# Latent attention on one core: token transposes ahead of the context products, scores one slot later in two pairs, expert choice placed sooner

**Trace summary.** How to read it: one execution, slowest core, us unless ns; L and a number is a source line. 1 busy time by engine, 2 the same in 40 slices (tenths; PEclk the granted TensorE clock), 3 DMA queues, 4 the chain that set the end, 5 groups by cost and what they waited for, 6 DMA issues and landing times. The chain is left out here.

```text
span 1581.7 us, 80271 instructions
## 1 busy us (share of the span) xinstructions
PE 1519.9 (96%) x32004; PEld 1290.4 (82%) x32004; DVE 1213.7 (77%) x3509; ACT 917.0 (58%) x2620; POOL 681.7 (43%) x1076
## 2 busy tenths in 40 slices
PE   7999999999999999999999999999999999999795
PEld 5787888797777877787878786899999999999574
DVE  7898888686777777777777775688888888888654
ACT  5887888544555555555455554666666666666241
POOL 4668766322333333333333332344444444444346
PEclk9999999999999999999999999999999999999897
DMA  4214222121221000010111010212222121212331
GB/s 115 67 50 132 77 61 63 45 60 47 57 58 30 27 27 27 27 29 27 30 30 30 27 28 26 55 46 66 56 52 63 45 63 45 65 48 58 100 100 32
DMA packets 157680, 82.73 MB, mean 52 GB/s; under 512 B 17641, under 2 KB 153115, under 8 KB 157568
## 3 DMA queue, kind: packets, MB, share of 16 engines
q1 hardware_dynamic: 154800, 77.68, 18.3%
q0 software_dynamic: 2048, 3.15, 0.6%
q10 hardware_dynamic: 720, 0.33, 0.1%
HBM read 61.03 MB, written 21.27 MB: 52 GB/s over the span
## 5 line engine op out<-in xcount | busy, mean ns | idle before, releaser
L1534 PE MATMUL bank<-diff_xT,diff_w_score 128*32 128x128 f32 x8192 | 249.3, 273 | 1.7 <-DVE diff_z L1767 0.9
L1534 PEld LDWEIGHTS bank<-diff_xT,diff_w_score 128*32 128x32 f32 x8192 | 219.2, 110 | 28.4 <-issue 13.1
L1662 ACT ACTIVATE diff_keys<-bank 128x512 f32<-128x512 f32 x256 | 152.5, 596 | 147.4 <-PE bank L1534 147.4
L2141 ACT ACTIVATE lat_prob<-bank,lat_neg_max 128x128 f32<-128x128 f32 x512 | 181.1, 367 | 95.0 <-DVE lat_neg_max L2296 93.1
L1852 POOL TENSOR_TENSOR diff_prob<-diff_prob,diff_inv_sum 128x512 f32<-128x512 f32 x64 | 67.2, 1050 | 336.6 <-DVE diff_inv_sum L1755 336.6
L2358 POOL TENSOR_TENSOR lat_prob<-lat_prob,lat_inv_sum 128x512 f32<-128x512 f32 x128 | 133.6, 1044 | 147.7 <-DVE lat_inv_sum L2278 146.8
L2064 PE MATMUL bank<-lat_catT,lat_query 128*128 128x128 f32 x1024 | 139.4, 279 | 2.3 <-ACT lat_query L2152 2.1
L2032 PE MATMUL bank<-lat_catT,lat_w_score 128*128 128x128 f32 x1024 | 137.9, 278 | 3.2 <-issue 2.6
L2052 PE MATMUL bank<-lat_w_vo,lat_ctxT 128*128 128x128 f32 x1024 | 130.3, 275 | 1.1 <-ACT lat_ctxT L2164 1.1
L2032 PEld LDWEIGHTS bank<-lat_catT,lat_w_score 128*128 128x128 f32 x1024 | 124.4, 192 | 4.9 <-issue 3.9
L2064 PEld LDWEIGHTS bank<-lat_catT,lat_query 128*128 128x128 f32 x1024 | 124.4, 192 | 4.7 <-ACT lat_query L2152 3.7
(11 more groups left out here) (274 smaller groups left out, 3635.4 us busy)
## 6 DMA issues: line engine op xcount, KB each, us to landing
lat_c_rep<-cat SPq DMA_DIRECT2D x128, 128.0 KB
stage<-low_y SPq DMA_DIRECT2D x64, 64.0 KB, 1.6
diff_x_rep<-stage SPq DMA_DIRECT2D x128, 32.0 KB, 1.7
lat_c_t<-cat SPq DMA_DIRECT2D x32, 128.0 KB, 2.1
exp_w<-in_L_ffn_w_dram SPq DMA_DIRECT2D x16, 256.0 KB
expert_rows<-latw_zeros SPq DMA_DIRECT2D x4, 548.0 KB, 6.1
exp_rows<-expert_rows SPq DMA_DIRECT2D x8, 274.0 KB
low_x_t<-in_x_dram SPq DMA_DIRECT2D x32, 64.0 KB, 1.9
```

The costliest lines, as they stand in the source:

```text
L1534: last = nc.tensor.matmul(ring[(k + d) % 2][at, j * P:(j + 1) * P], w_score[:, H1 * (k // 2) + HS * d + 4 * (k % 2) + j, at], xT[:, :], st ...
L1662: nc.scalar.activation(keys[:, k // 2, 4 * (k % 2):4 * (k % 2) + 4, :].rearrange("p h t -> p (h t)"), ring[(k + d) % 2][:, :], ACT.Copy).t ...
L2141: last = nc.scalar.activation(prob[:, q, m, :], ps_s[q][:, m * T:(m + 1) * T], ACT.Exp, bias=neg_max[:, q, m:m + 1], accum_out=row_sum[:, ...
```

**Starting point.**

| what | value |
|---|---|
| median of three executions | 1582.58 us |
| the profiled execution, its own time | 1583.49 us |
| its span in the trace | 1581.7 us |
| TensorE (PE) busy over the span | 1519.9 us (96%) |
| VectorE (DVE), ScalarE (ACT), GpSimd (POOL) busy | 1213.7, 917.0, 681.7 us |
| PE busy from 1200 to 1250 us, in the loop over pairs | 49.78 of 50 us |
| the same: DVE, ACT, POOL | 41.37, 31.76, 22.09 us |
| PE busy from 1450 to 1500 us, where the pairs drain | 39.45 of 50 us |

**Reference program.**

```
# latent attention: x here is the 64-token context, latents the decoder's tokens
xn, ln_lat = layer_norm(x, g1, b1), layer_norm(latents, g2, b2)
q = ln_lat @ Wq
k, v = split(concatenate([xn, ln_lat], axis=1) @ Wkv, 2)      # 128 tokens per sequence
weight = softmax(where(mask, einsum('bhld,bhnd->bhln', q*scale, k*scale), neg))
x = layernorm(x_dec + einsum('bhln,bhnd->bhld', weight, v).reshape(b, l, H*D) @ Wout)
# experts: one per token by argmax, place in the expert by a running count
gate, idx = max(softmax(x @ router_w)), argmax(...)
pos = cumsum(one_hot(idx)) - 1                                # dropped if pos >= 512
h = relu(expert_inputs @ w1 + b1);  out = h @ w2 + b2         # 512 hidden features
x = layernorm(x + gate * out)
```

**Modification.** On TensorE the transposes of the next pair's tokens are issued ahead of the context products instead of behind them, with the same wait for step 3 of the expert choice. In the first two pairs the scores of a slot are issued behind the queries of the next slot, and slot 8 issues two slots' scores. VectorE makes the expert choice (steps 1 to 5) in slot 2 right behind the transpose of the probabilities instead of at the end of the slot; in the two pairs after the last it stays in slot 1. In the expert stage the transposes of the second expert's rows, and the copy of them, come in the middle of the first expert's hidden products instead of ahead of them.

```diff
+        def behind(i):
+            return isinstance(i, int) and i < 2
@@ tensor, pair(i, par), slot c, n = 4 * i + c
                         queries(n, c, par)
                         if isinstance(i, int) and i == 0:
                             core.keep_busy(ps_c[3], 3)
+                        if isinstance(i, int) and n == 1:
+                            pe.wait_ge(latent.vo_copied, 4)
+                        if behind(i) and n > 0 or isinstance(i, int) and n == 8:
+                            if c == 0:
+                                scores(n - 1, i - 1, 3, 1 - par)
+                            else:
+                                scores(n - 1, i, c - 1, par)
...
+                    if c == 3 and live(i) and live(i + 1):
+                        if live(i - 3):
+                            pe.wait_ge(step_done, STEPS * (i - 3) + 3)
+                        transpose_cat(i + 1)
                     if c == 3 and live(i - 1):
                         pe.wait_ge(rep_loaded, 64 * i)
                         pe.wait_ge(pT_done, 4 * i)
                         wait(pe, z_done, i - 1)
                         contexts(i - 1, 1 - par, 0)
                         contexts(i - 1, 1 - par, 1)
-                    if c == 3 and live(i) and live(i + 1):
-                        if live(i - 3):
-                            pe.wait_ge(step_done, STEPS * (i - 3) + 3)
-                        transpose_cat(i + 1)
-                    if live(i):
-                        if isinstance(i, int) and n == 0:
-                            pe.wait_ge(latent.vo_copied, 4)
+                    if live(i) and not behind(i):
                         scores(n, i, c, par)
@@ vector, pair(i, par)
                         nc.vector.transpose(probT[...], prob[...]).then_inc(pT_done, 1)
+                    if c == 2 and live(i - 3) and not (last(i, 1) or last(i, 2)):
+                        choose_expert(i, par)
                     if live(i) if c > 0 else live(i - 1):
                         dve.wait_ge(exp_done, n)
...
-                    if c == (1 if last(i, 1) or last(i, 2) else 2) and live(i - 3):
+                    if c == 1 and (last(i, 1) or last(i, 2)) and live(i - 3):
                         choose_expert(i, par)
@@ Experts.tensor, hidden(e)
             for t in range(NT):
+                if e == 0 and t == 2:
+                    transpose_rows(1)
...
         for e in range(E):
-            if e + 1 < E:
+            if 0 < e < E - 1:
                 transpose_rows(e + 1)
@@ Experts.scalar
         for e in range(E):
-            if e + 1 < E:
+            if 0 < e < E - 1:
                 take_rows(e + 1)
             wait(act, self.out_done, NR * (e - 1))
             for t in range(NT):
+                if e == 0 and t == 1:
+                    take_rows(1)
```

**Predicted.** The prediction took TensorE to set the time in the loop over pairs (busy 49.78 of 50 us). It summed 1582.6 + 10 - 0.5 - 1 = 1591 us, called 1590.5 us likeliest, between 1578.5 and 1597, with a 0.66 chance of slower.

**After the run.** New time over old: 1.0056, so slower.

The changed kernel takes 1590.59 us (median of 5, 1589.74 to 1593.07) against 1582.09 us before (5 runs). The ratio is 1.0056, with a 95% interval of 1.0042 to 1.0071: slower by 0.56%. The profiled execution took 1590.59 us, its span is 1588.9 us.

A forecast was written before the change was run, and what follows sets the result against it.

The forecast's parts named there:

- loop: token transposes ahead of the context products, choice sooner: Loop over pairs: TensorE reaches the moved transposes before step three of the expert choice is done; +11 us, booked as +10.
- first two pairs: scores a slot later: First two pairs: later scores hide the query copy but lengthen a chain; 8 slots could give 4 us, 0.5 us counted.
- expert stage: second transposes later: Expert stage: no more wait of 1.06 us for the second expert's rows ahead of the first hidden products; -1 us.
- a stall of 0.4 us in each of 28 pairs: Fourth to thirty-first pair: TensorE arrives at 1216.05, step three of the choice comes at 1216.46; +11 us.
- nothing is won back: Loop: the copy of the transposed tokens was not waited for there, so no gain offsets the stall.
- let the residual sum wait for the output products: Loop, VectorE: residual sum at 1214.86 waits for the output products just ahead, so VectorE can't be ready for TensorE.
- the right chain: First two pairs: later scores put a query product into the chain from query copy over scores, exponentials to copy after next.
- with part of the wait for transposed tokens: First two pairs: part of the wait for transposed tokens is included in the 0.5 us gain counted for later scores.
- the hoped gain of hiding 0.5 us a slot: First two pairs: score weight loads idle 0.53 us a slot for the query copy; scores a slot later hide this.
- the removed wait of 1.06 us for the second expert's rows: Expert stage: this wait ahead of the first hidden products goes away; -1 us.

**Why the total was right and its terms were not.**

The kernel became slower by 0.56%, from 1582.1 to 1590.6 us, and the forecast was 1590.5 us. That hit is luck in good part: two errors of about 4 us cancelled. The loss has two causes. In the loop TensorE waits for a step of the expert choice that used to be done in time (about 6 of the 8.9 us). In the first two pairs it waits for a copy that stands behind delayed exponentials, and then runs at the lower clock (about 4 us). The parts, run alone:

| part | forecast | alone on the chip (from the ratio) |
|---|---|---|
| loop: token transposes ahead of the context products, choice sooner | +10 | +6.0 us (+3.2 to +8.7) |
| first two pairs: scores a slot later | -0.5 | +4.0 us (+1.7 to +6.0) |
| expert stage: second transposes later | -1 | -1.9 us (-3.5 to -0.3) |
| sum | +8.5 | +8.1 us; together 1.0056, +8.9 us |

**The main cause, the loop.** The forecast said that TensorE, which sets the time there, would come to the transposes before the third step of the expert choice was done, and would stand. That is what happens. With the loop's part alone the kernel is slower by 0.38%, and TensorE's weight loads are idle ahead of the transposes for 0.49 and 0.21 us in alternating pairs. With the same order on TensorE and only the choice one VectorE operation sooner, ahead of the 0.70 us transpose of the probabilities, that idle time is gone, the 30 pairs take 458.2 instead of 467.4 us, and the kernel takes 1579.81 us, 0.15% less than before the change. With the choice sooner but TensorE's order left alone the loop does not grow (460.6 against 461.6 us). So it is neither the order on TensorE nor the work order on VectorE, but the wait between them.

No run here tried without that wait, so why it is needed is not shown. The transposes write columns 0 to 255 of the bank whose columns 384 to 391 VectorE reads as logits, so no data is shared. The Trainium skill, in "PSUM — Partial Sum Buffer", section "PSUM bank collisions raise a hardware error", says that TensorE's write and VectorE's read of one bank in the same partitions collide even at different columns. By that rule the wait guards the bank, not the data.

**The step that mis-sized the loop.** The forecast took a stall of 0.4 us in each of 28 pairs, some 11 us, booked 10 of it, and said that nothing is won back. Both were off. Summed over these 28 pairs of the trace with the loop's part alone, the weight loads idle 8.4 us ahead of the transposes: under 0.1 us in each of the first three of the pairs, and 0.49 and 0.21 us in turn, mean 0.35 us, in most of the others. The switch into the 32-row loads of the context products added 0.05 us a pair, 1.4 us in all (0.17 us of idle time ahead of them instead of 0.12). And something was won back: before, the weight loads of the first queries idled 0.31 us in every second pair, at the jump of the loop, 3.7 us in all. With the transposes ahead of the context products that idle time is gone. The sum, 8.4 + 1.4 - 3.7 = 6.1 us, is what the trace shows from the first token transposes to the context products of pair 30: 489.8 us with the loop's part alone, 483.8 before. Where the stall is mended the same sum is 1.4 - 3.7 = -2.3 us, and the trace shows -3.2 us (480.6 us). The missing 0.9 us is about what the choice sooner, with TensorE's order left alone, took off the loop (1.0 us); why it does is not shown.

Two details of the timing were wrong too. The forecast let the residual sum wait for the output products. In the changed kernel these ended at 1203.00, and the sum was issued at 1203.49, when VectorE was through with the row maxima (issued at 1202.89, 0.69 us long). And TensorE's loads begin 0.21 us behind the end of step 3, where nothing was counted.

**The step that failed, the start.** The forecast named the right chain (query copy, scores, maxima, exponentials, query copy after next) and then booked a gain of 0.5 us, "with part of the wait for transposed tokens". The scores later alone cost 4.0 us, and that wait is where most of it arose: it grew from 0.64 to 2.84 us. The scores of slot 2 come later, hence its exponentials, and ScalarE's copy of the next pair's tokens stands behind those exponentials in ScalarE's queue. TensorE idles for it, and then runs at half the clock. In the changed kernel 0.50 was granted from 992 to 995 us, the queries' eight matmuls took 2.08 instead of 1.16 us, and the scores behind them 1.74 instead of 1.06 us. With that copy moved ahead of the exponentials the wait was 0.47 us, the clock stayed at 1.00, and the kernel took 1582.82 us against 1583.05 us. But this only undid the damage: the hoped gain of hiding 0.5 us a slot isn't there, because TensorE then waits for the next copy of the queries, and in the second pair the slots stay 2.8 us apart.

**The expert stage.** The forecast gave 1 us for the removed wait of 1.06 us for the second expert's rows. Alone the edit measured -1.9 us, with an interval that holds -1, but the traces do not show a gain. From the first transposes to the weight loads of the first output products there are 8.77 us with this edit alone and 8.78 us in five kernels that left this stage as it was. One wait has taken the place of another: with the stage as it was the second transposes waited 0.78 us for the copy of the first rows, and with the edit the first hidden products wait 0.69 us for that copy. In the trace of the kernel before, from which the 1.06 us were read, the stretch took 10.79 us, above all because the hidden products ran at a granted clock of 0.57 from 1501 to 1505 us. So this step of the forecast is not borne out, and where the measured 1.9 us come from stays open.

**What the traces differ by and the change did not cause.** The drain of the pairs took 1.5 us more after the change. It also did so with the expert stage's edit alone (28.49 against 26.81 us), where nothing up to that point was changed, and stayed at 26.9 us with the loop's part alone. There the clock falls in one run and not in another. In the changed kernel it was 0.82 and 0.84 from 1480 to 1490 us, and the weight loads of the last context products took 4.8 us, where they took 3.2 us before. The first 979 us, not changed, were 2.2 us shorter in the changed kernel's profiled execution (977.28); from 100 to 200 us its clock was 1.00, against 0.98 before. In the eight traces of this case that stretch, the same code in all, took 975.2 to 982.4 us. So one profile can be off by several microseconds in code that nobody touched, and only the medians of several runs judge the parts.

**What to carry to other kernels.**

When work is moved sooner on a saturated engine, every wait that comes with it has to be met sooner too: write down, from the trace, when the awaited step ends and when the engine will now arrive, and mend the producer's order first. Here one VectorE operation of 0.70 us decided between 0.15% faster and 0.38% slower. And when a product is delayed in a software pipeline, look in the other engines' queues for what stands behind it in program order: a copy that has nothing to do with it may be what the critical engine waits for. Last, before a wait is booked as a gain, look at what would be waited for in its place, and compare the stage with every trace in which it is unchanged: here the trace of the kernel before showed a stage 2 us slower than five other traces of the same code.

**What the runs showed of the hardware that was not expected.**

- The idle time at the jump of TensorE's loop depends on what stands ahead of it. It was 0.31 us in every second pair in the five kernels where token transposes and their copy came late in the pair, and it was not there in the three where they came ahead of the 3.3 us of context loads. A likely reason, which no run isolated: before, the rank matmuls at the end of the pair waited for that copy, so that TensorE's sequencer could not run ahead over the jump.
- Weight loads idle 0.12 to 0.17 us at the switch from 128-row to 32-row loads, and 0.33 us at the switch back, in all eight kernels, whatever follows (token transposes or scores).
- From the end of a VectorE step to the weight load on TensorE that waits for it there are 0.21 us (1204.97 to 1205.18, and 1202.19 to 1202.40 with the loop's part alone).
- A wait of 2.84 us at the start was followed by a stretch at half the clock in both kernels with that wait: about 3 us in the changed kernel (992 to 995 us) and 6 us with the later scores alone (993 to 999 us). With 0.47 us in its place the clock stayed full.
- The clock also differed in code that was the same: the weight loads of the last context products took 3.2 us in three of the eight traces and 4.6 to 4.9 us in the other five (0.82 and 0.84 granted from 1480 to 1490 us in the changed kernel), and the first expert's eight hidden products took 5.29 us before and 3.60 us with the loop's part alone.
